# Key stage of a fused RWKV block on eight cores: the squares of groups 0 and 4 and the relu of group 0 move ahead of work on the WKV recurrence

**Trace summary.** How to read it: one execution, slowest core, us unless ns; L and a number is a source line. 1 busy time by engine, 2 the same in 40 slices (tenths; PEclk the granted TensorE clock), 3 DMA queues, 4 the chain that set the end, 5 groups by cost and what they waited for, 6 DMA issues and landing times.

```text
span 2640.4 us, 40600 instructions; the slowest of 8 cores (2612.8 to 2640.4 us)
## 1 busy us (share of the span) xinstructions
PE 2535.1 (96%) x14080; PEld 1377.7 (52%) x14080; DVE 1291.0 (49%) x1824; ACT 890.1 (34%) x1292; POOL 265.9 (10%) x574
## 2 busy tenths in 40 slices
PE   5999998799999999999999999999999999999998
PEld 2444445577777676764444444444444444444443
DVE  5888884687888876323544443122222222222222
ACT  5666644467666665530000002111111212111110
POOL 2132211111111110100011101000000000000000
PEclk8999999899999999999999999999999999999999
DMA  9677879565656565779988786720202020101010
GB/s 200 225 223 244 248 230 244 171 211 191 204 188 205 189 193 175 164 165 245 255 253 235 216 249 158 111 88 9 87 17 80 20 77 25 72 31 66 33 49 33
DMA packets 250603, 401.16 MB, mean 152 GB/s; under 512 B 12832, under 2 KB 129568, under 8 KB 250400
## 3 DMA queue, kind: packets, MB, share of 16 engines
q1 hardware_dynamic: 176592, 262.22, 31.0%
q0 software_dynamic: 37520, 46.14, 12.2%
q10 hardware_dynamic: 36288, 90.19, 9.2%
HBM read 293.65 MB, written 150.99 MB: 168 GB/s over the span
## 4 chain that ended last, share of the span: by engine, by line
PE 71%; DVE 9%; DMA 9%; issue 5%; ACT 3%; SPq 2%; ACTq 1%; DVEq 0%; POOL 0%; POOLq 0%
PE psum L1432 25%; PE psum L1262 14%; PE psum L1445 13%; PE psum L902 9%; PE psum L491 6%; DMA arena<-x 5%; DMA arena<-w_d 3%; DVE arena L261 2%; PE psum L919 2%; DVE arena L977 1%; DVE arena L267 1%; DMA fk_d<-arena 1%; DVE arena L993 1%; PE psum L477 1%; PE psum L941 1%
## 5 line engine op out<-in xcount | busy, mean ns | idle before, releaser
L1432 PE MATMUL psum<-arena 128*128 128x512 bf16 x3072 | 666.2, 380 | 2.4 <-DVE arena L1481 2.4
L902 PE MATMUL psum<-arena 128*128 128x256 bf16 x4096 | 467.2, 274 | 32.0 <-DVE arena L977 32.0
L1432 PEld LDWEIGHTS psum<-arena 128*128 128x128 bf16 x3072 | 301.0, 98 | 366.3 <-issue 5.1
L902 PEld LDWEIGHTS psum<-arena 128*128 128x128 bf16 x4096 | 402.2, 98 | 87.8 <-issue 35.9
L1262 PE MATMUL psum<-arena 128*128 128x512 bf16 x1920 | 416.5, 380 | 4.4 <-DMA arena<-fk_d 2.6
L1481 DVE SCALAR_TENSOR_TENSOR arena<-psum,arena 128x512 bf16<-128x512 f32 x192 | 132.6, 691 | 508.2 <-PE psum L1432 505.6
L491 PE MATMUL psum<-arena 128*128 128x512 bf16 x1536 | 347.2, 382 | 19.9 <-ACT arena L663 11.7
L1445 PE MATMUL psum<-arena 128*128 128x512 bf16 x1536 | 337.4, 379 | 0.0
L1461 ACT ACTIVATE arena<-psum 128x512 bf16<-128x512 f32 x192 | 114.5, 597 | 630.2 <-PE psum L1432 630.2
L1262 PEld LDWEIGHTS psum<-arena 128*128 128x128 bf16 x1920 | 188.0, 98 | 232.5 <-issue 7.7
L491 PEld LDWEIGHTS psum<-arena 128*128 128x128 bf16 x1536 | 150.7, 98 | 193.0 <-issue 29.7
(11 more groups left out here) (101 smaller groups left out, 1961.2 us busy)
## 6 DMA issues: line engine op xcount, KB each, us to landing
w_d<-arena SPq DMA_DIRECT2D x96, 512.0 KB, 5.4
arena<-w_d SPq DMA_DIRECT2D x64, 768.0 KB, 5.9
arena<-x SPq DMA_DIRECT2D x68, 512.0 KB, 8.3
fk_d<-arena ACTq DMA_DIRECT2D x128, 256.0 KB, 4.0
arena<-fk_d SPq DMA_DIRECT2D x32, 1024.0 KB, 10.1
arena<-y_tm SPq DMA_DIRECT2D x64, 512.0 KB, 7.4
x_tm<-arena ACTq DMA_DIRECT2D x32, 512.0 KB, 3.2
arena<-x_tm SPq DMA_DIRECT2D x32, 512.0 KB, 9.2
```

The lines of the kernel that those rows point to most:

```text
L902: ins = e.matmul(fkb[2 * (g % 2) + j // 2][:, :, j % 2, :], fwk_sb[g][:, kc, j * 128:j * 128 + 128], mk2[i % 2][:, kc, :], start=(kc == 0) ...
L1432: ins = e.matmul(bank[2 * (n % 2) + w], wt, yf[:, kc, :], start=(kc == 0), stop=(kc == DC - 1))
```

**Starting point.**

- median of three runs: 2648.43 us (2644.48 to 2784.03)
- profiled execution: 2641.97 us
- span of the profiled core (core 5): 2640.4 us
- spans of the cores: 2612.8 to 2640.4 us
- granted clock, mean of core 5: 0.991
- TensorE busy: 2535.1 us (96%)
- VectorE busy: 1291.0 us (49%)
- ScalarE busy: 890.1 us (34%)
- key matmuls (L902), first and last start: 439.1 and 1163.4 us

**Task.**

```python
k, v, sr = ...                          # from layer_norm(x) and its time shift
out = wkv(w, time_first, k, v)          # recurrence over the tokens, per channel
x = x + out * sr @ w_output
xn2 = layer_norm(x, ln2_w, ln2_b)
lx2 = time_shift(xn2)
fk = (xn2 * f_time_mix_k + lx2 * (1.0 - f_time_mix_k)) @ f_w_key      # 1024 -> 4096
fr = (xn2 * f_time_mix_r + lx2 * (1.0 - f_time_mix_r)) @ f_w_recept
vk = jnp.square(jax.nn.relu(fk)) @ f_w_value
x = x + jax.nn.sigmoid(fr) * vk
```

**Modification.** In steps 1 to 15, VectorE makes the square of group 0 before the second WKV unit's scan and no longer between that scan and its ratio. The square of group 4 is made before the ratio of the third unit and no longer after it. ScalarE makes the relu of group 0 before the reciprocal of the first unit and no longer after it. No operation is added or taken out, and step 0 of VectorE is as it was.

```diff
             if more:
                 c_x1(e, i + 1, (2, 3))
+            c_relu2(e, i, 0)
             if w:
                 w_scan(e, v + 1)
-            c_relu2(e, i, 0)
-            if w:
                 w_ratio(e, v + 1)
                 w_y(e, v)
             c_relu2(e, i, 2)
...
             if w:
                 w_y(e, v + 1)
+            c_relu2(e, i, 4)
             if w4:
                 w_ratio(e, v + 2)
             for g in range(4, 8):
-                if g < 7:
+                if 4 < g < 7:
                     c_relu2(e, i, g)
...
             if more:
                 c_sums(e, i + 1, 0)
+            c_relu(e, i, 0)
             if w and i > 0:
                 w_recip(e, v)
-            c_relu(e, i, 0)
             if more and i > 0:
                 c_sums(e, i + 1, 1)
```

**Forecast.** TensorE was taken to bound the key stage; 2 to 7 us gained over 12 steps, less 1 or 2 us for the square of group 4, gave about 4 us: 2643 us, range 2633 to 2655 us.

**Effect.** About level: a run takes 0.43% more time than it did.

The changed kernel takes 2657.84 us, the kernel before 2646.14 us, both medians of ten runs on one chip. The ratio is 1.0043, with a 95% interval of 1.0031 to 1.0054: slower by about 12 us, and outside the range of the prediction by 3 us. The ratio leaves out executions in which the cores of one die ran at a lower granted clock.

A forecast was written before the change was run, and what follows sets the result against it.

The forecast's parts named there:

- At most 22.7 us could be gained: Key stage, steps 1 to 12: TensorE's waits for VectorE's squares, without step 0's long one, cap the gain at 22.7 us, 0.9%.
- The wait of group 2, 1.26 us, goes: TensorE, group 2: the square of group 0 ends near 830.4, before group 1 ends at 831.5, so the 1.26 us wait goes.
- The square of group 1 on ScalarE will end 0.4 us later: ScalarE waits 0.4 us for group 0; square 1 ends near 836.1, group 3 starts about 836.2, gaining 0.2 to 0.6 us.
- What group 3 gains, the step gains: Key stage: the 0.2 to 0.6 us a step at group 3 counts over 12 steps as about 2 to 7 us.
- The square of group 4 has four microseconds to spare: VectorE: square 4 ends at 802.7, group 6 starts four microseconds later; moving it idles VectorE about 0.5 us, costing 1 or 2.
- The way to the other side: VectorE's product, store, load and scan set the step: 0.7 us more in 11 steps, about 8 us, 2655 us; slower-by-over-2% chance 0.01.

**Why the prediction was wrong.**

The measured outcome, 0.43% slower (2657.84 against 2646.14 us), has two causes, each about 0.5 us in every step with four WKV units. The step grew from 45.54 to 46.58 us.

**The main cause is the square of group 4 ahead of the third unit's ratio.** In most steps (65 of 80) VectorE reaches it before or just as ScalarE ends the relu of that group, so that it starts 21.69 us after group 0, 0.17 us behind the relu. VectorE idles for it, 0.4 us in the median, up to 1.4 us, and 1.00 us here (changed kernel, core 5):

```profile
903.48 0.67 DVE L286 SCALAR_TENSOR_TENSOR arena<-arena 128x512 bf16<-128x512 f32 x1
905.15 1.22 DVE L977 SCALAR_TENSOR_TENSOR arena<-psum,arena 128x1024 bf16<-128x1024 f32 x1 [1.00 <-ACT arena L1093]
```

Behind it VectorE has no gap for 21 us, so the idle time arrives whole at the square of group 5, at the last reciprocal and at the sigmoid that frees the banks of the next output projection. TensorE waits 0.5 and 0.3 us there. With this one move alone the step took 46.12 us and the kernel 1.0050 times as long; with it put back in the changed kernel the step fell from 46.58 to 46.03 us and the ratio from 1.0043 to 1.0020.

**The second cause is the square of group 0 ahead of the scan.** The relu of group 0, moved ahead too, waits about 0.5 us for TensorE, so the layer-norm sums end 0.63 us later (GpSimd's factors start at 10.00 instead of 9.37 us after group 0). That move alone still gained: the factors then took 2.50 us instead of 3.16, the normalisation started at 12.70 instead of 13.13 us, the step took 45.06 us, and the ratio was 0.9994 (0.9984 to 1.0004). With the square of group 0 moved as well, VectorE's second ratio and product come later and fall on GpSimd's factors, which take 3.45 us; the normalisation starts at 13.59 us, and the transposes and the four groups behind them with it. The third scan, which waits for a load that the same product releases, starts at 18.26 instead of 16.50 us. The step was 46.03 us and the ratio 1.0020. Of the 0.97 us that this square added, 0.25 us come from the late load: with the product placed earlier the third scan started at 16.50 us again and the step took 45.38 us, 0.40 us of the difference being the normalisation. The square of group 0 was never moved without the relu.

Point by point:

- *At most 22.7 us could be gained, as TensorE waits no longer for VectorE's squares.* No variant gained more than 0.2%, about 5 us. It said nothing of new waits, and there the time went: TensorE's waits in ten steps grew from 14.5 to 27.0 us.
- *The wait of group 2, 1.26 us, goes.* It did: groups 0 to 2 ran without a gap.
- *The square of group 1 on ScalarE will end 0.4 us later, so group 3 still gains 0.2 to 0.6 us.* The direction was right, the size was not: the square of group 1 began 10.84 us after group 0 where it had begun at 10.21, 0.63 us later, and group 3 started at 12.04 us where it had started at 11.99. The gain was 0; in the medians of all cores group 3 started 0.14 us later (12.04 against 11.90 us).
- *What group 3 gains, the step gains.* This step failed. Group 4 does not follow group 3 but the transposes, and these wait for sums, factors and apply. That chain was left out of the sum, and it became 0.46 us longer. In 50 of 80 steps of the kernel before, moreover, the next step did not follow TensorE's groups but VectorE's third scan, 27.72 us behind it.
- *The square of group 4 has four microseconds to spare and costs 1 or 2 us in all.* This step failed too. Group 6, its reader, started at 803.04 us in the kernel before, 0.3 us after the square; the four microseconds belong to group 7, at 806.97 us:

```profile
801.51 1.22 DVE L977 SCALAR_TENSOR_TENSOR arena<-psum,arena 128x1024 bf16<-128x1024 f32 x1
...
803.04 3.66 PE L902 MATMUL psum<-arena 128*128 128x256 bf16 x32
...
806.97 3.66 PE L902 MATMUL psum<-arena 128*128 128x256 bf16 x32
```

  And the idle time was given 1 or 2 us for the whole stage where it costs 0.55 us in each of eleven steps, 6 us.
- *The way to the other side: 0.7 us a step in VectorE's chain of product, store, load and scan, 2655 us.* The size was nearly right (1.04 us a step), and the idle time ahead of square 4 was named. Its premise held in 50 of 80 steps of the kernel before, whose length the load for the third scan set. In the changed kernel the chain begins at another place: in most steps VectorE's work up to the last reciprocal starts with the relu of group 4 and no longer with that load, and only 17 of 80 steps follow the load. With the product placed earlier the third scan started 1.76 us earlier, and the step became only 0.40 us shorter, just as much as the normalisation came earlier.
- *The range, 2633 to 2655 us, with 2643 us as likeliest.* A gain of 4 us on the 2648.4 us measured until then would be 2644 us; that is a trifle. The loss in the stage from the first receptance matmul to the end of the last is 8.4 us (684.6 to 693.0 us, mean of the cores). Another 3 us of the profiled difference lie ahead of the changed code: the first key group starts at 438.9 us before and 442.3 us after, mean of the cores. In the six other kernels it starts at 442.1 to 445.7 us, with the same code ahead of it. Whether this is chance of single profiles stays open. The 8.4 us alone are 0.3%, the lower end of the measured interval.

Open too is how much of the 1.0050 with the square of group 4 alone is the step: 7.4 us of the stage explain 0.3%.

**What to carry to other kernels.**

Moving an operation ahead of others on its engine is free only if its input is ready by then; otherwise the engine buys an idle gap, and one that has no slack behind it passes the gap on whole. Follow the moved work to the end of the step, by way of every engine that feeds the next wait, and not only to the wait that it removes: here 1.3 us removed at group 2 were back at group 3, and the transposes behind it waited for a chain that was not counted. Look for the instruction behind which the next step follows at a constant distance, here the third scan with 27.72 us: that tells which chain sets the step before anything is moved. Where small GpSimd operations lie on the path, see what VectorE runs beside them.

**What the runs showed of the hardware.**

- Two GpSimd operations on 128x2 elements took 0.22 us each when VectorE was idle, and 0.75 and 0.64 us when they started while VectorE ran an operation with two SBUF inputs; each then ended within 0.07 us of the end of VectorE's. One of them that started 0.02 us ahead of such an operation took 0.22 us, in the kernel before (833.94 and 833.96 us). Beside VectorE's square, which reads one input from PSUM, a GpSimd operation (L186) took 0.19 to 0.20 us as without it. The seven dependent operations took 2.5 us with no overlap (square 0 behind the scan, relu 0 moved), 3.16 us in the kernel before, where two later ones of them were stretched to 0.60 and 0.46 us, and 3.45 us in the changed kernel, where the first two were. The Trainium skill, page "SBUF — State Buffer", section "Who interferes with whom", says that a VectorE instruction with two SBUF inputs contends with a GpSimd instruction that reads SBUF, and that the contention is an exclusive lock on a shared pair of ports. The rows here agree.
- A step whose chain starts behind a relu and not behind a load repeats almost exactly: in the changed kernel 62 of 80 steps on the eight cores take 46.55 to 46.60 us, and with only the relu moved 55 of 80 take 45.0 to 45.1 us. In the kernel before they vary from 44.3 to 47.1 us from the second step on. There the next step starts 27.72 us after the third scan in 50 of 80 steps, and that scan waits for a load that took 4.7 to 8.1 us from issue to landing, 5.8 us in the median (core 5, 560 to 1010 us).
